# ScalarE's order in the first layer norm, and the tile finishing and loading of the last stage, in an eight-core recurrent-layer kernel

### What does this kernel compute?

```python
xn = _layernorm(x, axis=-1)                      # x: 4 x 4096 x 1024, float32
s = attn(xn, input_weights, xis, proj_matrix)    # random features: exp(...) @ exp(...).T
h = silu((xn @ w1.T) * w1_s) * ((xn @ w2.T) * w2_s)   # 1024 -> 4096
h = gelu((h @ h1.T) * h1_s)                           # 4096 -> 4096
h = gelu((h @ h2.T) * h2_s)
g = silu((h @ w3.T) * w3_s)                           # 4096 -> 1024
x = x + s * g
```

### Which lines change?

ScalarE's two operations for 1/std of the first half are recorded ahead of all four squares of the second half, instead of between the second and the third. In the last w3 stage the tiles of row group r (0 to 2) are finished after units 0 to 3 of group r + 1, instead of units 4 to 6 of their own group and unit 0 of the next; those of group 3 are finished after units 4 to 6 of group 3, as before. The loads of tiles 0 to 3 are recorded after unit 3 of group 0 (before: unit 1), those of tiles 4 to 7 after unit 0 of group 1 (before: unit 5 of group 0, between two stores), and those of tiles 8 to 11 and 12 to 15 after unit 6 of groups 1 and 2 (before: unit 5).

```diff
         ln_mean(0, *lnf[0:3])
-        ln_square(1, b_x, b_q, 0)
-        ln_square(1, b_x, b_q, 1)
         ln_center(0, b_x, ft[0], 0)
         ln_var(0)
         ln_rstd(0)
-        ln_square(1, b_x, b_q, 2)
-        ln_square(1, b_x, b_q, 3)
+        for jj in range(4):
+            ln_square(1, b_x, b_q, jj)
         ln_center(0, b_x, ft[0], 1)
...
                     def edge(u, m):
-                        if u >= 4 or (u == 0 and r > 0):
+                        if r > 0 and u < 4 or r == 3 and u > 3:
                             finish()
                         if r == 3 and u == 5:
                             finish()
-                        if r == 0 and u == 1:
+                        if r == 0 and u == 3:
                             load(0, [end["u4"]], [end["u5"], now(d_s)])
-                        elif r == 0 and u == 5:
+                        elif r == 1 and u == 0:
                             load(4, [], [end["u6"]])
-                        elif r in (1, 2) and u == 5:
+                        elif r in (1, 2) and u == 6:
                             load(4 * r + 4, [y_tok[n_] for n_ in range(4 * r - 4, 4 * r)], [])
```

### Where does the old version spend its time?

How to read it: one execution, slowest core, us unless ns; L and a number is a source line. 1 busy time by engine, 2 the same in 40 slices (tenths; PEclk the granted TensorE clock), 3 DMA queues, 4 the chain that set the end, 5 groups by cost and what they waited for, 6 DMA issues and landing times.

```text
span 2391.9 us, 30125 instructions; the slowest of 8 cores (2381.6 to 2391.9 us)
## 1 busy us (share of the span) xinstructions
PE 2351.6 (98%) x10856; PEld 1063.1 (44%) x10856; DVE 1139.1 (48%) x1386; ACT 416.7 (17%) x589; POOL 227.9 (10%) x393
## 2 busy tenths in 40 slices
PE   6999999999999999999999999999999999999988
PEld 2444444444444444444444444444444444444434
DVE  2533444444654444463661333444444644444566
ACT  3112111111111111111623112111111111111111
POOL 1000000000000000012040000010000000000000
PEclk8999999999999999999999999999999999999999
DMA  7644355656665656598633443465656756565696
GB/s 107 123 78 73 62 102 94 105 90 109 130 122 88 109 86 109 86 196 131 122 106 100 77 80 62 75 107 92 104 95 98 154 95 104 91 108 89 114 200 170
DMA packets 92307, 253.70 MB, mean 106 GB/s; under 512 B 9856, under 2 KB 28416, under 8 KB 91904
## 3 DMA queue, kind: packets, MB, share of 16 engines
q0 software_dynamic: 57168, 192.96, 51.2%
q1 hardware_dynamic: 34992, 58.81, 7.9%
HBM read 415.31 MB, written 29.36 MB: 186 GB/s over the span
## 4 chain that ended last, share of the span: by engine, by line
PE 95%; DMA 3%; DVE 1%; ACT 0%; issue 0%; POOL 0%; SPq 0%; DVEq 0%; ACTq 0%; POOLq 0%
PE pb L157 94%; DMA blk<-s_hbm 1%; PE pb L335 1%; DMA blk<-xT 1%; DMA wring<-w3p 1%; PE pb L235 0%; PE pb L234 0%; DVE blk L268 0%; DVE blk L306 0%; DVE blk L262 0%; POOL blk L215 0%; DVE blk L862 0%; DVE blk L864 0%; DVE wring L369 0%; POOL wring L184 0%
## 5 line engine op out<-in xcount | busy, mean ns | idle before, releaser
L157 PE MATMUL pb<-blk,wring 128*128 128x512 bf16 x10016 | 2164.6, 379 | 11.2 <-DVE wring L369 8.7
L157 PEld LDWEIGHTS pb<-blk,wring 128*128 128x128 bf16 x10016 | 980.2, 98 | 1195.3 <-issue 15.6
L369 DVE TENSOR_TENSOR wring<-wring 128x2048 bf16<-128x2048 bf16 x216 | 264.7, 1225 | 49.0 <-DVE tmp L445 17.0
L306 DVE SCALAR_TENSOR_TENSOR blk<-pb,cols,stg 128x512 bf16<-128x512 f32 x128 | 96.1, 751 | 268.1 <-PE pb L157 222.0
L376 DVE TENSOR_TENSOR wring<-wring 128x2048 bf16<-128x2048 bf16 x144 | 176.4, 1225 | 15.0
L492 ACT ACTIVATE blk<-pb,cols 128x512 bf16<-128x512 f32 x64 | 44.0, 687 | 664.6 <-DVE tmp L421 664.5
L492 ACT ACTIVATE blk<-tmp,cols 128x512 bf16<-128x512 f32 x128 | 92.4, 722 | 343.9 <-DVE tmp L428 179.8
L301 ACT ACTIVATE stg<-pb,cols 128x512 bf16<-128x512 f32 x128 | 87.9, 687 | 338.4 <-PE pb L157 323.0
L157 PE MATMUL pb<-blk 128*128 128x512 bf16 x640 | 138.6, 379 | 0.0
L184 POOL DMA_DIRECT2D wring<-h1p x128 | 67.6, 528 | 740.4 <-PE pb L157 740.4
L428 DVE TENSOR_TENSOR tmp<-pb,tmp 128x512 f32<-128x512 f32 x72 | 49.8, 692 | 184.5 <-PE pb L157 184.5
(11 more groups left out here) (72 smaller groups left out, 524.1 us busy)
## 6 DMA issues: line engine op xcount, KB each, us to landing
wring<-h1p POOLq DMA_DIRECT2D x128, 512.0 KB, 6.9
wring<-h2p POOLq DMA_DIRECT2D x128, 512.0 KB, 7.4
wring<-w12p POOLq DMA_DIRECT2D x64, 512.0 KB, 5.6
wring<-w3p POOLq DMA_DIRECT2D x32, 512.0 KB, 10.1
blk<-xT SPq DMA_DIRECT2D x32, 256.0 KB, 7.4
y<-blk SPq DMA_DIRECT2D x32, 256.0 KB, 3.0
blk<-xT POOLq DMA_DIRECT2D x16, 256.0 KB, 22.5
s_hbm<-blk SPq DMA_DIRECT2D x16, 256.0 KB, 2.1
```

What stands on the lines that cost most here:

```text
L157: ii = t.matmul(p[bk], lhs, rhs, start=(not onto and i == 0), stop=(i == n - 1), skip_group_check=onto)
L306: a = V(lambda: v.scalar_tensor_tensor(kt(h[q], row), p[b2], w2s_c[:, oc:oc + 1], stg[:, ts_, :], op0=ALU.mult, op1=ALU.mult), m2, a)
L369: tok = V(lambda: v.tensor_add(wring[:, so, :], wring[:, slots[ka][0], :], wring[:, slots[kb][0], :]), *toks, slots[ka][1], slots[kb][1])
```

### What were the times without the change?

| what | value |
|---|---|
| time, median of 3 runs | 2392.03 us (2391.66 to 2392.38) |
| the profiled execution's own time / its span | 2392.99 us / 2391.9 us |
| spans of cores 0 to 7 | 2382.0, 2390.9, 2383.8, 2390.2, 2381.6, 2390.1, 2384.2, 2391.9 us |
| busy: TensorE, VectorE, ScalarE, GpSimd | 98%, 48%, 17%, 10% |
| the chain that ended last, by engine | TensorE 95%, DMA 3%, VectorE 1% |
| mean DMA rate | 106 GB/s |

### What happened to the run time?

The edit saved 0.76% of the run time.

The changed kernel takes 2373.96 us (median of 4 runs, 2373.73 to 2374.18); the kernel before, run beside it, 2392.03 us. The ratio is 0.9924, with a 95% interval of 0.9905 to 0.9944: 18 us, or 0.76%, less. All times and ratios of kernels here are over the executions in which no die ran at a lower granted clock than the other; one of the kernel before, at 2619.05 us, is left out.

What follows compares the result with a forecast made beforehand. TensorE, 98% busy, was taken to bound the kernel, so only its stalls and slow-clock stretches could be won: 2392.0 - 10.1 (head) - 9.3 (last stage) + 1.5 (possible load stall), given as about 2373 us, range 2367 to 2383.

Steps and rivals of the forecast that it cites:

- Head: First layer norm: with 1/std no longer behind two squares of the second half, TensorE starts near 22 us; 10.1 us gained.
- bound on the landing of the three weight blocks: Head: the weights TensorE needs first are queued ahead of the second half's x, so they land by about 26.6 us.
- Last stage: Last w3 stage: finishing one group later lets the weight sums pass; 9.3 us gained, less 1.5 for a possible load stall.
- Clock after the stall: Last w3 stage: after idling 7.41 us TensorE restarts at granted clock 0.66, costing 1.9 us more, counted in the 9.3.
- what would follow the first loads: Last w3 stage: tiles 4 to 7 load at once while the DMA is full, perhaps a microsecond or two; 1.5 taken off.
- Slower by three stalls of 9.3 us: Last stage: early loads hold back weights and tile 3, stalling three row boundaries 9.3 us each; 2400 us; slower, chance 0.02.
- The slowest core: Across cores: those lacking the long stall are near 2382 us and win less there, but are not the slowest.

### Why was the prediction right?

The kernel before took 2392.03 us and the changed one 2373.96; I had forecast "about 2373", with 2367 to 2383 as the range. The terms of my sum (2392.0 - 10.1 - 9.3 + 1.5) in fact make 2374.1, so I had added them up a microsecond short. The measured outcome has one main cause, in two places: an operation that was ready stood in an engine's program order behind one that waited for a DMA, and TensorE, 98% busy, was fed by what came after. With ScalarE's reorder alone the kernel took 2382.29 us (the kernel before, beside it, 2392.63), with the last stage's change alone 2383.62 (beside it 2392.18); the two ratios multiply to 0.992, which is the ratio of the whole. The half of the last stage's edit that moves the loads is worth nothing: without it the kernel took 2374.14.

**Head, forecast 10.1 us.** The step was that the logarithm and exponential for 1/std, 1.59 us together, stood behind squares whose x landed at 27.9 us, though the variance was there at 18.9. This held: the time from the variance operation's start to the first weight matmul fell from 13.98 to 3.81 us, 10.2 less, and the median with this part alone fell by 2392.63 - 2382.29 = 10.3. No loss shows in the 2,300 us that follow. One premise was not worked out: the forecast's bound on the landing of the three weight blocks that TensorE needs first was 26.6 us, which by itself does not allow a start near 22. They were issued at 4.5 to 5.6 us and took 12.7 to 18.5 to land, and TensorE started at 22.8 on the profiled core, waiting for 1/std and not for weights. The wait left there, 6.1 us on every core, is the serial chain through VectorE and ScalarE.

**Last stage, forecast 9.3 us (7.4 of idling and 1.9 of slow restart) less 1.5.** The step was that VectorE, waiting in order for tile 1's x and s, held back the weight sums of the next row group. The changed kernel's longest TensorE wait there is 1.3 us instead of 7.4, and the kernel with this part alone gained 2392.18 - 2383.62 = 8.6 us against a net forecast of 7.8. The forecast counted only the 5.35 us that VectorE sat on tile 1's load; tile 0's finish just before had sat 3.83 us on its own, which is how VectorE came to be so late. Three runs tie the stall to the wait: with the loads put back to their old places but the finishes moved the time stayed at 2374.14 us; with the finishes put back but the loads moved it went to 2388.46; and with the finishes at their old places and only the first four tiles' loads left out, it took 2373.1, so the finishes' own work costs nothing there. The Trainium skill, "PSUM — Partial Sum Buffer", section "Engine vs sequencer instructions", says that the ScalarE and VectorE queues are strict first in, first out; the trace agrees: in the kernel before, VectorE's last addition of row group 0 began at 2311.97 us, right behind the finish, although TensorE had begun the next group at about 2303.4 (it stopped at 2306.9, 16 matmuls of 0.217 us into it).

**Clock after the stall, forecast 1.9 us.** Right, as far as the rows show. The granted clock of 0.66 over 10 us, on which the forecast rested, is a mean of two levels: in the kernel before, after 7.4 us of idling, it was 0.50 from 2314 to 2318 us (1.2 GHz; 9 matmuls) and 0.99 from 2318 to 2322 (2.4 GHz; 20 matmuls). After the 1.3 us that are left it is 1.00, and 83 matmuls take 18.07 us, 0.218 each, so nothing is lost at the restart. The head did not win this: the clock was 0.50 when TensorE began on the weights in both kernels, after 16.3 us of waiting (32 to 36 us) and after 6.1 (24 to 26 us). The forecast had no term for it, and needed none.

**Wrong: what would follow the first loads.** I had written that tiles 4 to 7 would now be loaded at once behind tiles 0 to 3, and had taken off 1.5 us for a stall that this might leave. They are not: after unit 0 of row group 1 the finish, with its store, is recorded ahead of the loads, and SyncE's queue issues in order, so the first of them went out at 2301.89 us, behind the store at 2301.51. The 1.5 us were nearly right in size by luck: TensorE's 1.34 us of idling come from row group 1's own weights, for which the sums waited 2.62 us. And the fear was unfounded: with these loads truly issued at once (at 2275.07), TensorE's wait was no longer than 1.4 us on any core.

**Slower by three stalls of 9.3 us, chance 0.02.** It did not happen. The way there was to be loads that come early and crowd out the weights. A stall at a second row boundary does exist, but from loads that come late: with the loads moved and the finishes left in their own row group, one core stalled 5.46 us at the start of group 1 and 4.83 us at the start of group 3, and the kernel took 2388.46 us. With the late finishes of the changed kernel these loads have landed by the time that they are needed: in its profile no finish of any core waited for one.

**The slowest core.** That cores without the long stall would gain less was right (one went from 2382.0 to 2369.7, another from 2391.9 to 2370.1), so the spread fell from 10.3 to 3.3 us. An average core gained about 15.5 us, the slowest 18.9.

### What carries over to other kernels?

Where TensorE is nearly always busy, look for its few long waits and ask, on the engine that ended each, what stood in front of the releasing operation in program order: an operation that waits for a DMA belongs behind everything that is already fed. A consumer of a load can be moved later in the order at no cost when nothing near depends on it; move the load's issue only after checking which stores stand ahead of it in the same queue; here the load's move gained nothing, and without the finishes' move it cost 6 us. And with independent cores the time is that of the core on which the wait comes out longest, so a stall that a few cores have costs its full length.

### What did the runs show of the hardware?

Which cores the load lands late on changes from kernel to kernel and from run to run: with ScalarE's order alone the wait in the last stage was 2.9 us on one core and 7.5 on another of the same execution, and core 1, the one with 2.9, ended at 2372.2 us there and at 2378.7 in the next execution. In that stage the two kinds of DMA share the engines about equally. The DMA view of the kernel before, 2276 to 2330 us (packets, MB, share of 16 engines; q1 carries the x and s loads, the reloads and the stores, q0 the weights):

```profile
q1 hardware_dynamic: 3114, 6.57, 48.2%
q0 software_dynamic: 1066, 3.91, 45.8%
```

Over the whole kernel a weight block of h1 landed in 6.9 us and an x tile in 7.4; in this stretch of the last stage the medians were 14.7 us for a w3 block and 14.9 and 19.9 us for x and s tiles. The Trainium skill, "DMA: Bandwidth & Descriptors", section "Issuing engines are not separate DMA queues", says that transfers started by different engines run on the same 16 DMA engines and interleave; the trace agrees, in that the two queues' shares of the same 16 engines add up to 94%.

Also unexpected: when eight more loads were issued right behind the first eight, SyncE needed 29 us for them (2275.07 to 2304.0) instead of 5.5 us for the first eight. Whether the queue was full or something else held it was not tried; no engine that mattered waited for it.
